# Head denominators folded into small factors, norm constants moved into ScalarE's bias, and the first group's heads in two PSUM banks by turns

**Trace summary.** One profiled execution on the slowest core, in us unless ns is written; L12 is line 12 of the kernel. 1 busy time (PEld: TensorE's weight loads), 2 busy tenths in 40 slices (PEclk: granted clock), 3 DMA queues, 4 the chain that ended last, 5 costly groups with the idle time before them and its releaser, 6 DMA issues.

```text
span 1243.0 us, 27121 instructions
## 1 busy us (share of the span) xinstructions
PE 1108.4 (89%) x11540; PEld 839.4 (68%) x11540; DVE 987.5 (79%) x1249; ACT 733.2 (59%) x1725; POOL 15.0 (1%) x31
## 2 busy tenths in 40 slices
PE   7866788999899998999899989999999988998886
PEld 6643556776676777777676767667776766776675
DVE  3499876899889988999899989998998989635222
ACT  3435442876577656776487647765676655544443
POOL 4000000000000000000000000000000000000000
PEclk9867766999999999999999989999999989998998
DMA  6721703022110402041113101131104010000000
GB/s 200 229 106 44 232 10 119 36 63 86 34 60 3 137 35 69 3 137 35 35 37 108 64 10 60 23 116 44 52 2 137 35 61 1 2 2 10 2 1 9
DMA packets 52792, 76.09 MB, mean 61 GB/s; under 512 B 13696, under 2 KB 37504, under 8 KB 52672
## 3 DMA queue, kind: packets, MB, share of 16 engines
q1 hardware_dynamic: 51968, 73.81, 18.6%
q0 software_dynamic: 704, 0.56, 0.2%
HBM read 62.55 MB, written 10.75 MB: 59 GB/s over the span
## 4 chain that ended last, share of the span: by engine, by line
PE 57%; DVE 15%; ACT 8%; issue 5%; DVEq 0%; ACTq 0%
PE ps L620 7%; PE heads L630 6%; PE ps L698 6%; PE ps L691 4%; PE heads L651 4%; PE ps L601 4%; PE heads L659 3%; PE ps L525 3%; DVE ring L1043 3%; PE ps L492 3%; DVE mx L1142 2%; PE ps L549 2%; PE ps L582 1%; PE ps L579 1%; PE ps L676 1%
## 5 line engine op out<-in xcount | busy, mean ns | idle before, releaser
L1043 DVE TENSOR_TENSOR_SCAN ring<-dec,ring 128x1024 f32<-128x1024 f32 x128 | 292.1, 2282 | 0.0
L824 ACT ACTIVATE dec<-dts,a_neg 128x254 f32<-128x254 f32 x512 | 215.3, 498 | 19.5 <-DVE ring L1043 13.6
L1036 DVE TENSOR_TENSOR ring<-dtus,bs 128x1024 f32<-128x1024 f32 x128 | 155.1, 1217 | 3.9 <-DMA dtus<-th 2.0
L1052 DVE TENSOR_TENSOR ring<-ring,cs 128x1024 f32<-128x1024 f32 x128 | 155.9, 1218 | 1.3
L1142 DVE TENSOR_REDUCE mx<-heads 128x16 f32<-128x2048 f32 x48 | 109.7, 2285 | 56.5 <-PE heads L651 55.7
L897 ACT ACTIVATE pr<-heads 128x512 f32<-128x512 f32 x192 | 99.1, 602 | 39.9 <-PE heads L664 39.9
L698 PE MATMUL ps<-aT,wo_f 128*128 128x256 f32 x384 | 100.3, 404 | 15.7 <-DVE aT L1151 15.4
L525 PE MATMUL ps<-ring,fold 128*32 128x256 f32 x1024 | 89.1, 416 | 20.8 <-DVE ring L1052 20.1
L691 PE MATMUL ps<-node,we_f 128*128 128x256 f32 x384 | 99.9, 405 | 0.0
L620 PE MATMUL ps<-node,wq_f 128*128 128x256 f32 x384 | 94.9, 390 | 3.4 <-ACT node L912 3.4
L698 PEld LDWEIGHTS ps<-aT,wo_f 128*128 128x128 f32 x384 | 74.2, 198 | 33.6 <-DVE aT L1151 23.5
(11 more groups left out here) (180 smaller groups left out, 1756.3 us busy)
## 6 DMA issues: line engine op xcount, KB each, us to landing
dts<-dt_rows SPq DMA_DIRECT2D x31, 512.0 KB, 3.9
dtus<-dt_rows SPq DMA_DIRECT2D x31, 512.0 KB, 5.2
node<-in_w_edgeT SPq DMA_DIRECT2D x18, 256.0 KB, 3.3
bs<-bc_rows SPq DMA_DIRECT2D x32, 128.0 KB, 5.1
cs<-bc_rows SPq DMA_DIRECT2D x32, 128.0 KB, 5.3
dt_rows<-dt SPq DMA_DIRECT2D x32, 128.0 KB, 2.4
dt_rows<-th SPq DMA_DIRECT2D x32, 128.0 KB, 2.4
xin<-in_x SPq DMA_DIRECT2D x8, 256.0 KB, 3.0
```

Of the source, the lines that this page charges most:

```text
L824: last = fn(dec[k % 2][:, blk, :, 1:L], dts[c % 2][:, blk, :].rearrange("p (b t) -> p b t", b=GB)[:, :, 1:L], ACT.Exp, scale=a_neg[:, c, b ...
L1036: v.tensor_tensor(ring[(i * UNITS + k) % RING][:], dtus[c % 2][:], bs[:, q:q + 1, :].broadcast_to([P, BLKS, T]), ALU.mult).then_inc(sig["i ...
L1043: v.tensor_tensor_scan(states, dec[k % 2][:].rearrange("p k b t -> p (k b t)"), states, 0.0, ALU.mult, ALU.add).then_inc(sig["state"], 1)
L1052: v.tensor_tensor(states[:], states[:], cs[:, q:q + 1, :].broadcast_to([P, BLKS, T]), ALU.mult).then_inc(sig["outflow"], 1)
```

**Starting point.**

| | us |
|---|---|
| median of 3 | 1247.11 |
| lowest to highest | 1245.56 to 1249.92 |
| profiled execution | 1245.05 |
| its span | 1243.0 |
| PE busy | 1108.4 (89%) |
| DVE busy | 987.5 (79%) |
| ACT busy | 733.2 (59%) |

**Reference program.**

```python
def _layernorm(x, axis=-1, eps=1e-05):
    m = jnp.mean(x, axis=axis, keepdims=True)
    v = jnp.var(x, axis=axis, keepdims=True)
    return (x - m) / jnp.sqrt(v + eps)

# state-space block (_L0_attn_ref): in_proj, conv, silu, x_proj, dt_proj, softplus, then
    def step(h, inp):
        dA_t, dBu_t = inp
        h = dA_t * h + dBu_t
        return (h, h)
...
# gated attention with four heads of 64 (_L0_xattn_ref)
        log_fg_matrix = jnp.where(causal, fg_matrix, -jnp.inf)
        log_D = log_fg_matrix + jnp.swapaxes(igate_preact, -2, -1)
        max_log_D = jnp.max(log_D, axis=-1, keepdims=True)
        D = jnp.exp(log_D - max_log_D)
        qk = jnp.einsum('bhsd,bhtd->bhst', q, k) / jnp.sqrt(jnp.asarray(dh, q.dtype))
        C = qk * D
        normalizer = jnp.maximum(jnp.abs(jnp.sum(C, axis=-1, keepdims=True)), jnp.exp(-max_log_D))
        C_norm = C / (normalizer + EPS_BACKEND)
        return jnp.einsum('bhst,bhtd->bhsd', C_norm, v)

    def _multihead_layernorm(x, scale):
        mean = jnp.mean(x, axis=-1, keepdims=True)
        var = jnp.var(x, axis=-1, keepdims=True)
        xn = (x - mean) * jax.lax.rsqrt(var + EPS_LN)
        return xn * scale.reshape(NH, 1, DH)
...
# six nodes of attention over earlier nodes (_L0_ffn_ref), each
        q = ew[c, 0] * (nodes[in_q] @ We[eq] + be[eq])
        k = ew[c, 1] * (nodes[in_k] @ We[ek] + be[ek])
        v = ew[c, 2] * (nodes[in_v] @ We[ev] + be[ev])
        o = _mha(q, k, v, Wq[c], Wk[c], Wv[c], Wo[c])
        nodes[c] = act_w[c] * o + q
...
x = x + _L0_attn_ref(_layernorm(x, axis=-1), ...)
x = x + _L0_xattn_ref(_layernorm(x, axis=-1), ctx_1024, ctx_1024, ...)
x = x + _L0_ffn_ref(_layernorm(x, axis=-1), ...)      # x: (16, 128, 256) f32, ctx_1024 the same
```

**Patch.**

1. The heads' division by the denominator is not done on the 512 columns of `hn` any more. `den2` is the square of the inverse denominator, the variance of the undivided heads is multiplied by it, and after the inverse root that factor is multiplied by `den`. The scaling of the mean by 1/64 is merged into the subtraction.
2. The constants that the norms add to the variance are the bias of ScalarE's Ln, which now reads the variance itself; the VectorE addition is gone in the four layer norms, and in the heads' norm it is merged.
3. Only in the first group, the heads use `ED` and `FA` by turns, and the scores of head h + 1 come in the list ahead of the values of head h.
4. The slots of all parts are given anew; the 24 matmuls of zeros stand between slots -381 and -136 instead of -356 and -49.

```diff
--- before.py
+++ after.py
@@ -87,36 +87,39 @@
             U_STEPS += [("u", "gather", _k // CUNITS - 1)]
 U_STEPS += [("u", "weigh", UNITS - 1), ("u", "add", UNITS - 1), ("u", "gather", IC - 1)]
 X_STEPS = [("x", "ml", k) for k in range(5)]
+X0_STEPS = X_STEPS + [("x", "hs", 0)]
 for _h in range(XH):
     X_STEPS += [("x", "hs", _h), ("x", "hv", _h)]
+    X0_STEPS += [("x", "hs", _h + 1)] * (_h + 1 < XH) + [("x", "hv", _h)]
 X_STEPS += [("x", "norm", 0), ("x", "out", 0), ("x", "out", 1)]
+X0_STEPS += X_STEPS[-3:]
 P_STEPS = [("p", "prep", n) for n in range(3 * NODES)]
 
-A_AT = [-100, -69, -67, -66, -64, -63, -59, -58, -55, -44, -41]
-U_AT = [-41, -40, -40, -40, -38, -32, -32, -32, -32, -32, -32, -32, -32, -28, -28, -26, -25, -25, -25, -25, -24,
-        -23, -23, -21, -21, -21, -20, -18, -17, -17, -17, -17, -16, -15, -14, -13, -13, -13, -13, -12, -11, -10,
-        -10, -10, -3, -3, -2, -2, 1, 1, 1, 1, 2, 2, 2, 2, 2, 5, 5, 5, 7, 7, 9, 9, 9, 9, 9, 9, 10, 10, 10, 11,
-        11, 13, 13, 13, 13, 13, 15, 17, 19, 19, 19, 22, 22, 22, 22, 22, 22, 22, 22, 22, 24, 25, 25, 25, 26, 28,
-        28, 31, 31, 31, 33, 33, 33, 33, 35, 35]
-X_AT = [24, 37, 41, 42, 45, 47, 49, 51, 53, 55, 56, 57, 57, 59, 63, 64]
-P_AT = [-375, -372, -372, -355, -301, -192, -92, -67, -63, -54, -39, -32, -22, -18, -14, -5, -3, 0]
-
-
-A_SH = [-244, -12, 1, 1, 1, 1, 1, 1]
-U_SH = [-14, 1, 1, 1, 1, 1, 1, 1]
+A_AT = [-101, -70, -69, -67, -66, -64, -60, -59, -56, -45, -42]
+U_AT = [-39, -39, -39, -39, -36, -34, -32, -32, -32, -32, -32, -32, -32, -28, -27, -25, -25, -25, -25, -25, -23,
+        -23, -23, -22, -22, -21, -20, -19, -19, -19, -17, -17, -17, -16, -16, -14, -14, -14, -13, -12, -11, -5,
+        -4, -4, -4, -3, -3, -2, -2, -1, 0, 0, 0, 1, 1, 1, 2, 3, 6, 6, 6, 6, 9, 9, 9, 9, 9, 9, 10, 10, 10, 11,
+        11, 13, 13, 13, 13, 13, 14, 17, 20, 20, 21, 21, 22, 22, 22, 22, 22, 22, 22, 22, 25, 27, 27, 27, 27, 28,
+        28, 30, 30, 32, 32, 32, 33, 33, 35, 35]
+X_AT = [24, 37, 40, 42, 45, 47, 49, 50, 53, 55, 56, 57, 57, 58, 63, 64]
+P_AT = [-393, -392, -392, -352, -342, -192, -83, -81, -73, -63, -51, -33, -24, -21, -17, -8, 0, 1]
+
+
+A_SH = [-261, -7, 2, 2, 2, 2, 2, 2]
+U_SH = [-10, 1, 1, 1, 1, 1, 1, 1]
 X_SH = [1, 1, 1, 1, 1, 1, 1, 1]
 AT = (("a", A_STEPS, A_AT, A_SH), ("u", U_STEPS, U_AT, U_SH), ("x", X_STEPS, X_AT, X_SH))
 
 ORDER = [(FSLOTS * g + n, 0, g, n, step) for g in range(NG) for n, step in enumerate(F_STEPS)]
 for _rank, (_name, _steps, _at, _shift) in enumerate(AT):
     ORDER += [(FSLOTS * (g - 1) + at + _shift[g], 1 + _rank, g, n, step)
-              for g in range(NG) for n, (step, at) in enumerate(zip(_steps, _at))]
+              for g in range(NG) for n, (step, at) in enumerate(zip(_steps if g or _name != "x" else X0_STEPS, _at))]
 ORDER += [(at, 4, 0, n, step) for n, (step, at) in enumerate(zip(P_STEPS, P_AT))]
 
 WARM_FIRST = 10
 W_STEPS = [("w", "warm", n) for n in range(24)]
-W_AT = [-356, -356, -336, -335, -279, -267, -257, -190, -180, -154, -142, -142, -130, -130, -130, -128, -127,
-        -127, -122, -112, -98, -77, -55, -49]
+W_AT = [-381, -341, -318, -286, -254, -231, -231, -223, -223, -218, -218, -218, -216, -216, -216, -216, -213,
+        -213, -205, -199, -187, -165, -146, -136]
 ORDER += [(at, 5, 0, n, step) for n, (step, at) in enumerate(zip(W_STEPS, W_AT))]
 ORDER = [(step, g) for _, _, g, _, step in sorted(ORDER)]
 
@@ -157,7 +160,7 @@
     score_ps=NODES, prob=NODES * STEPS, attn_ps=NODES * HC,
     den_inv=NODES * HC, attn_ready=NODES * HC, node_ps=NODES, node_ready=NODES * HC,
     rows_ps=1, rows_read=1, ln_var4=1, ln_rstd4=1, out_ready=1,
-    vec_a=12, vec_m=26, vec_f=5, act_a=4, act_m=5, act_f=2 * NODES + 1,
+    vec_a=10, vec_m=22, vec_f=3, act_a=4, act_m=5, act_f=2 * NODES + 1,
 )
 
 PRE = ["pool_warm", "dt_first", "dtu_first", "stats_seen", "in_loaded", "alog_loaded", "win_loaded", "wing_loaded", "wx_loaded", "const_loaded", "pool_consts", "pool_zeros", "vec_consts", "prep_ps", "prep_read",
@@ -238,6 +241,7 @@
         rm = sb("rm", [P, 2, GB * XH])
         em = sb("em", [P, GB * XH])
         den = sb("den", [P, GB * XH])
+        den2 = sb("den2", [P, GB * XH])
         hmu = sb("hmu", [P, GB * XH])
         hva = sb("hva", [P, GB * XH])
 
@@ -263,6 +267,10 @@
         X0, X1, X2, X3 = [heads[:, j, :] for j in range(HPC)]
         AT_BANK = (FA[:], X0)
         ML = (ED, MA)
+
+        def head_bank(i, h):
+            return MA if i else (ED, FA)[h % 2]
+
         K_BANK = (X2, *(ED[:],) * (NODES - 1))
 
         stage = {n: t[:, :, :].rearrange("p a b -> p (a b)").rearrange("p (a b) -> p a b", a=HC)
@@ -574,19 +582,21 @@
                 hp, rs = h // 2, slice(h % 2 * XD, (h % 2 + 1) * XD)
                 if h == 0:
                     after(pe, "gates_rows", i, 1)
+                elif i:
+                    after(pe, "h_read", i, h)
                 else:
-                    after(pe, "h_read", i, h)
-                mm(ML[i > 0][:, 0:T], negid[0:XH, h:h + 1].broadcast_to([XH, P]), gmax, start=True, stop=False)
-                mm(ML[i > 0][:, 0:T], ident_bf[:], causal[:].unsqueeze(1).broadcast_to([P, GB, L]), start=False, stop=True)
+                    after(pe, "h_read", i, h - 1)
+                mm(head_bank(i, h)[:, 0:T], negid[0:XH, h:h + 1].broadcast_to([XH, P]), gmax, start=True, stop=False)
+                mm(head_bank(i, h)[:, 0:T], ident_bf[:], causal[:].unsqueeze(1).broadcast_to([P, GB, L]), start=False, stop=True)
                 for b in range(GB):
-                    last = mm(ML[i > 0][:, T + b * L:T + (b + 1) * L], ctxT[rs, hp, b * L:(b + 1) * L],
+                    last = mm(head_bank(i, h)[:, T + b * L:T + (b + 1) * L], ctxT[rs, hp, b * L:(b + 1) * L],
                               mqT[rs, hp, b * L:(b + 1) * L], start=True, stop=True, tile_position=(h % 2 * XD, 0))
                 last.then_inc(sig["sT_ps"], 1)
 
             def head_values(i, h):
                 after(pe, "cT_ready", i, h + 1)
                 for b in range(GB):
-                    last = mm(ML[i > 0][:, b * XP:(b + 1) * XP], cT[:, h % 2, b, :], vaug[:, b, h, :], start=True, stop=True)
+                    last = mm(head_bank(i, h)[:, b * XP:(b + 1) * XP], cT[:, h % 2, b, :], vaug[:, b, h, :], start=True, stop=True)
                 last.then_inc(sig["h_ps"], 1)
 
             def mlstm_out(i, step):
@@ -725,10 +735,10 @@
 
             a_chain, m_chain, f_chain = Chain(act, "act_a"), Chain(act, "act_m"), Chain(act, "act_f")
 
-            def rstd_of(chain, var_sig, done_sig, i, dst):
+            def rstd_of(chain, var_sig, done_sig, i, dst, var=None, eps=0.0):
 
                 after(act, var_sig, i, 1)
-                chain.link(fn(dst, dst, ACT.Ln))
+                chain.link(fn(dst, dst if var is None else var, ACT.Ln, bias=eps))
                 fn(dst, dst, ACT.Exp, scale=-0.5).then_inc(sig[done_sig], 1)
 
             def prep(_, n):
@@ -745,7 +755,7 @@
                 p = i % 2
                 if step == 0:
                     a_chain.start(i)
-                    rstd_of(a_chain, "ln_var1", "ln_rstd1", i, rstd[:])
+                    rstd_of(a_chain, "ln_var1", "ln_rstd1", i, rstd[:], mv[:, :, 1], LN_EPS)
                 if step == 1:
                     after(act, "xnT_ps", i, 1)
                     after(act, "dtu_stored", i - 1, 16 * BLKS)
@@ -833,7 +843,7 @@
                     after(act, "ctxT_ps", i, 1)
                     fn(ctxT[:].rearrange("p a b -> p (a b)"), ML[i > 0][:], ACT.Copy).then_inc(sig["ctxT_ready"], 1)
                 if step == 1:
-                    rstd_of(m_chain, "ln_var2", "ln_rstd2", i, mrstd[:])
+                    rstd_of(m_chain, "ln_var2", "ln_rstd2", i, mrstd[:], mmv[:, :, 1], LN_EPS)
                 if step == 2:
                     after(act, "qT_ps", i, 1)
                     fn(mqT.rearrange("p a b -> p (a b)"), ML[i > 0][:], ACT.Copy).then_inc(sig["qT_ready"], 1)
@@ -855,16 +865,16 @@
                 after(act, "sT_ps", i, h + 1)
                 after(act, "cT_ready", i, h - 1)
                 for b in range(GB):
-                    last = fn(dT[:, h % 2, b, :], ML[i > 0][:, b * L:(b + 1) * L], ACT.Exp,
+                    last = fn(dT[:, h % 2, b, :], head_bank(i, h)[:, b * L:(b + 1) * L], ACT.Exp,
                               bias=rm[:, 0, b * XH + h:b * XH + h + 1])
                 last.then_inc(sig["dT_ready"], 1)
 
             def head_norm(i, _):
-                rstd_of(m_chain, "hvar", "hrstd", i, hva[:])
+                rstd_of(m_chain, "hvar", "hrstd", i, hva[:], eps=HEAD_EPS)
 
             def mlstm_out(i, step):
                 if step == 0:
-                    rstd_of(m_chain, "ln_var3", "ln_rstd3", i, mrstd[:])
+                    rstd_of(m_chain, "ln_var3", "ln_rstd3", i, mrstd[:], mmv[:, :, 1], LN_EPS)
                     return
                 after(act, "n0T_ps", i, 1)
                 after(act, "k_ps", i - 1, NODES - 1)
@@ -913,7 +923,7 @@
```

(34 more changed lines are left out.)

**Estimate beforehand.** TensorE, busy for 950.69 of 1033.70 us from 209.3 us on, was taken as the bound, and its 6.5 us idle as the head stage's limit. Gains of 4.5 + 1 + 3 = 8.5 us gave 1238.5 us, range 1230 to 1246.

**Effect.** Run time stayed within half a per cent, down by 0.46%.

| | before | changed |
|---|---|---|
| median of 20 executions, us | 1245.41 | 1241.28 |
| lowest to highest | 1241.27 to 1249.92 | 1232.71 to 1245.10 |
| profiled execution, us | 1245.05 | 1243.0 |
| its span | 1243.0 | 1241.1 |

The ratio of the times is 0.9954, with a 95% interval of 0.9940 to 0.9969: 5.7 us faster (3.9 to 7.5). The executions of the changed kernel fall in two bunches, 7 between 1232.7 and 1236.2 us with a mean granted clock of 0.939 to 0.943, and 13 between 1240.7 and 1245.1 with 0.931 to 0.937. The profiled one is of the second bunch: its trace is 2.05 us faster than that of the kernel before, where the kernels differ by 5.7 us. So the trace shows where time goes, and the gain is taken from the ratio.

What follows compares the result with a forecast made beforehand.

Steps and rivals of the forecast that it cites:

- "faster": Outcome for the whole kernel's time: faster 0.77, against within 0.3% 0.14 and slower 0.09.
- three terms: Gains summed: second bank in first group's heads 4.5 us, norms 1 + 3 us, moved filler matmuls 0.
- Two banks save about 4.5 us: First group's heads, 171.0 to 197.9 us: next head's scores run during the current head's work; about 4.5 us, at most 6.5.
- The norms are worth 1 us in the first group and 3 in the other seven: Heads' norm and four norms per group: 1.3 us less VectorE work per group, mostly filling slack; 1 + 3 us gained.
- The moved zeros and slots cost nothing: Moved filler matmuls ahead of the first group's attention: they come where the clock is at half anyway; 0 us.
- The rival: Before first group's attention: last node's weights set the stage's end, new order starves scans; 5 us lost, 1252 us; slower 0.09.

**Why the prediction was right, and which of its steps were not.**

The main cause of the measured outcome is the norms' arithmetic. Put alone into the kernel before, it made it 10.2 us faster (ratio 0.9918, 0.9904 to 0.9932). The new slots took half of that back: alone they made the kernel 5.0 us slower (1.0040, 1.0022 to 1.0057), and the whole change with the old slots was 9.6 us faster (6.6 to 12.7) where the change as it is was 5.7 (3.9 to 7.5). The two banks alone gave 1.1 us, which is not clear of zero (0.9977 to 1.0005). 10.2 - 5.0 + 1.1 = 6.3 us stand against the 5.7 measured for all.

- *The forecast, 1238.5 us and 8.5 us faster, with "faster" the likeliest.* The direction is right and the time lies in the range. That the sum came near is luck: each of its three terms was wrong, by -3.4, +6.2 and -5.0 us, and the errors nearly made each other good.
- *Two banks save about 4.5 us of the first group's head stage, TensorE's idle time there being 6.5 us.* Mis-sized: 1.1 us. The forecast took TensorE's idle time for what can be won. In the kernel before its weight loads waited only 3.8 us for the one bank to be emptied, and with the second bank alone they waited 4.8 us for that. VectorE has 16 to 17 us of work in that stage, most of it the scans of 2.28 us and products of 1.22 us of the state-space part, in one fixed order with the heads' operations. With a second bank the next scores are written sooner, and then the copy that frees the other bank stands behind two of those products. In the changed kernel the stage did shrink by 4.2 us, but with the new slots alone it was already 1.3 us shorter, and it started 7.4 us later in the changed kernel's trace.
- *The norms are worth 1 us in the first group and 3 in the other seven, because most of VectorE's 10 us fills slack.* This step failed most: 10.2 us instead of 4. The size of the saved work was right: from the first operation of the heads' norm to the transposes behind the layer norm 9.99 us pass instead of 10.85 where the clock stays up. What failed is that most of it fills slack. TensorE is busy for 92% of the time behind 209 us, but the chain of waits does not run through TensorE all the time. At the end of a group it runs through the row of the heads' norm, from its first operation to the multiply that TensorE waits for (6.8 us in the kernel before), and in the middle through the norm of the next group's input; work put back in the middle, 1.2 us per group, cost 5.8 us, which that run does not divide between the place and the clock. Shorter rows on the chain are not the whole of it, though: the heads' norm alone brought the transposes 0.66 us forward at six of seven ends and the kernel nothing (1.0006, 0.9992 to 1.0021).
- *The moved zeros and slots cost nothing, as the clock is at half where the zeros come.* Failed: 5.0 us for the new slots alone. The premise did not hold either: in the changed kernel's trace most zeros run from 55.1 to 66.7 us, and from 58.4 us on the granted clock was 1.00 there. The cost is in the order of the steps: from the first scan to the first head 119.4 to 121.3 us pass in the three profiled kernels with the new slots, and 113.7 to 116.2 us in the eight with the old ones.
- *The rival, that preparing the last node's weights would hold the end of the stage and the new order would starve the scans.* The second half was there, the new order's cost in the first group, and it was outweighed. The first half did not come, but nearly: in the changed kernel TensorE had done with those weights and one product more 0.33 us ahead of the rows that the next transposes wait for, and was busy for 10.21 of the last 10.54 us.

What stays open is why the two parts of the norms give 10.2 us together, and alone 3.0 us (the constants of the layer norms) and -0.7 us (the heads' norm). One contribution is seen in the traces. In the kernel before, each of the seven ends of groups has a stretch of 3.4 or 6.8 us at a granted clock of 0.5, the 1.2 GHz level, which begins in or behind a wait of TensorE of 1.2 to 2.3 us. The wait has a part in it: at the three ends where zeros filled the wait of 2.3 us and no longer stretch came first, there was none. It does not always bring one: the first end of the changed kernel has waits of 1.4 us and no stretch.

What a stretch costs depends on what it hits:

- On the last projection of the node (3.1 to 3.5 us instead of 1.99), with VectorE's layer norm beside it: the keys behind it started 13.1 to 13.6 us after the norm's first operation, and 12.7 us where zeros had filled the wait and the stretch was gone. The kernel's time stayed the same with the wait filled (1.0004, 0.9989 to 1.0019), as four ends instead of three then had the longer stretch.
- With the heads' norm alone shortened it moved onto the keys of the next group (3.19 us instead of 1.89), and the turns took 132.9 to 133.1 us, no less than before.
- Across the norm, with 6.8 us, the chain runs through TensorE's slowed matmuls instead of the norm, and the way to the transposes was about 12 us whatever the norm's length.

The four profiled executions with both parts of the norms and nothing put back fit this. Behind the start of part f 1023.7 and 1023.6 us pass in the two with none and one of the seven ends of the last kind, and 1029.4 and 1030.4 us in the two with four and five. In the kernel before, with three, it is 1032.0. Of the norms alone, five executions took 1233.8 to 1236.0 us at a mean clock of 0.944 to 0.949 and one 1243.3 us at 0.938; that one was profiled. So a large part of the 10.2 us seems to be that the shorter norms let the stretches fall where they cost less. No run moved a stretch and left all else alone, so this is not shown.

The Trainium skill, page "TensorE: Matmul & The Clock Gate", section "HAM oscillation — how this bites in real kernels", tells of a loop that waits once per turn and comes back throttled every time, and takes half of the throttled time as its cost. The traces agree on the first part for the kernel before, with one stretch near each group's end; by that rule a stretch of 3.4 us would cost an estimated 1.7 us. On the path it cost less: the last projection did take 1.1 to 1.6 us longer, but the keys behind it started only 0.4 to 0.9 us later, as VectorE's layer norm ran beside it.

The Trainium skill, page "VectorE: DVE Perf Modes", section "The TRN2 errata — SBUF-src ops pay a fixed extra latency per instruction", says that operations that read SBUF pay a fixed price each, besides their elements. The traces agree: the removed addition on 128x2 took 170 ns, a quarter of the 691 ns of one on 128x512, so that four tiny ones in a row weigh as much as a wide pass.

**What to carry to other kernels.**

That one engine is busy for 92% of the time does not make the work of another slack: read in the chain of waits where it runs through the other engine. Here the work removed there was worth 10.2 us where 4 were counted. But a shorter row on the chain may also bring nothing by itself, as the 0.66 us per group of the heads' norm did. Before a buffer is added, read how long its producer waits for just that buffer (3.8 us here, against 6.5 us idle), and what stands ahead of the operation that frees it. When a change comes with a new order, time the code and the order apart: here the order alone cost half of what the code alone had won.

**What the runs showed of the hardware.**

The changed kernel took 1232.7 to 1245.1 us in different executions, with mean granted clocks of 0.931 to 0.943. Traces of two executions with the same norms show one place where such a difference lies: which of the groups' ends had 6.8 us, 3.4 us or nothing at half clock across the norm. In the changed kernel four of seven had 6.8 us and the groups' norms stood 132.96 us apart on average; in the execution with none of that kind, of a kernel which had only zeros added in the first 18 us, 132.26.

Another place is ahead of VectorE's first scan. In the eight profiled kernels with the old slots it started at 54.6 to 56.3 us where the granted clock from 20 to 40 us was 1.00 (three traces), and at 58.3 to 58.9 us where it was 0.83 (three traces).

A single execution before and after says little here: the profiled pair differs by 2.05 us, the kernels by 5.7.
